# Two attention branches on one core: the second branch's steps in a new order, and a quarter of the denominators on ScalarE

### What does this kernel compute?

```python
xn = layernorm(x)
x = x + attn(xn) + ffn(xn)

# attn: 16 heads of 16; q, k, v from _yat_dense
attn = einsum('bqhd,bkhd->bhqk', q, k); sq = attn * attn
w = softmax(sq / (nsum - 2.0 * sq + EPS)); out = einsum('bhqk,bkhd->bqhd', w, v) @ wo + bo

# ffn: two layers over 32 windows of 128 rows, 8 heads of 64
h = shift_token(x); q, k, v = split(h @ wqkv)
q, k = rotary_xpos(l2norm(q) * qs, l2norm(k) * ksc)
x = x + local_attention(q, k, v) @ wo          # this window and the one before
h = layernorm(shift_token(x)) * lg + lb
a, g = split(h @ w1 + b1)
x = x + (a * gelu(g)) @ w2 + b2
```

### What does the change do?

The second branch's work keeps its 64 slots a window, but a window's norm and inner layer now lie in slots 2 to 28 of the next window's 64, beside that window's projections (65 periods in all; slots left over run after the last step). The slot of each step on each engine stands in a table. The rotation of q moves from VectorE to GpSimd; the norm's reciprocal root moves from GpSimd to VectorE, its application from VectorE to ScalarE; the shift by one row, a DMA before, is a matmul. All three projections go through one PSUM bank, the two key blocks of a window lie side by side, the constant 8 on q is folded into the table of the rotation, the bias of the last matmul becomes a row of its weights, and a layer's weights are loaded in three parts. In the first branch ScalarE makes the denominators of the last 512 of each 2048 columns.

```diff
+    def denominators(m):          # act_attend
+        n, j = divmod(m, 8)
+        d = w[n % NW][:, j * G:(j + 1) * G]
+        act.wait_ge(s["emptied"], SLOT["S", m] + 1)
+        act.activation(d, d, ACT.Identity, bias=t["pole"][:, :], scale=-1.5 * SHRINK).then_inc(s["last_denoms"], 1)
...
             square(*piece(st + SCORES))
+        if piece(st + SCORES - 1) and (st + SCORES) % 4 == 0:
+            denominators(st + SCORES - 1)
...
-        pool.wait_ge(s["emptied"], SLOT["S", 4 * k + 3] + 1)          # products
-        pool.tensor_scalar(d, d, -1.5 * SHRINK, POLE * SHRINK, ALU.mult, ALU.add).then_inc(s["denoms"], 1)
+        pool.wait_ge(s["emptied"], SLOT["S", 4 * k + 2] + 1)
+        pool.tensor_scalar(d[:, 0:HALF - G], d[:, 0:HALF - G], -1.5 * SHRINK, POLE * SHRINK, ALU.mult,
+                           ALU.add).then_inc(s["denoms"], 1)
         pool.wait_ge(s["denoms"], k + 1)
+        pool.wait_ge(s["last_denoms"], k + 1)
...
+PE_X_TURN, PE_K_DOT, PE_Q_DOT, PE_V_DOT, PE_Q_TURN, PE_K_TURN = 0, 4, 6, 8, 20, 24
+PE_SIMS, PE_S_TURN, PE_PV, PE_O_TURN, PE_WO, PE_SHIFT = (28, 36), (42, 46), (50, 52), 56, 58, 62
+PE_H_TURN, PE_GATES, PE_EARLY, PE_LATE, PE_DOWN = 5, (8, 10), (12, 13), (16, 18), (21, 22)
+ACT_XT, ACT_K, ACT_Q, ACT_V, ACT_QT, ACT_KT = 1, 5, 7, 9, 21, 25
+ACT_EXPS, ACT_ST, ACT_OT, ACT_NORM, ACT_HT, ACT_GELU = ((32, 33), (40, 41)), (43, 47), 57, 3, 6, 14
+DVE_SSQ, DVE_TOPS, DVE_SUMS, DVE_SCALE, DVE_X1 = 12, (32, 40), 45, 56, 62
+DVE_STATS, DVE_GATE_EARLY, DVE_GATE_LATE, DVE_X2 = 2, 20, 21, 26
+POOL_SEAM, POOL_ROPE, POOL_NORMS, POOL_Q, POOL_K = 0, 4, (13, 14), (15, 16, 17), (18, 19, 20, 21)
+SP_LOAD, SP_QKV, SP_WO, SP_MLP, SP_STORE = 0, 14, 60, 26, 28
...
+def periods():
+    for i in range(NWIN + 1):
+        for slot in range(SLOTS):
+            yield slot, i if i < NWIN else None, i - 1 if i else None
...
+    def rotate_q(i, step):          # pool_ffn; the same four operations left dve_ffn
+        if step == 0:
+            pool.wait_ge(s["sq_sums"], 2 * i + 2)
+            pool.wait_ge(s["roped"], i + 1)
+            pool.tensor_tensor(tq[:, :, 0:hf], q3[:, :, hf:FD], sinq[:, :, 0:hf], ALU.mult)
+            pool.tensor_tensor(tq[:, :, hf:FD], q3[:, :, 0:hf], sinq[:, :, hf:FD], ALU.mult).then_inc(s["q_swapped"], 1)
+        if step == 1:
+            pool.wait_ge(s["q_swapped"], i + 1)
+            pool.tensor_tensor(q3, q3, cosq, ALU.mult).then_inc(s["q_straight"], 1)
+        if step == 2:
+            pool.wait_ge(s["q_straight"], i + 1)
+            pool.tensor_tensor(qk[:, 0, :], qk[:, 0, :], tmp[:, 0, :], ALU.add).then_inc(s["q_rot"], 1)
...
+    def shift(i):          # pe_ffn, in place of the DMA
+        mm = pe.matmul(ps[1][:, 0:P], f["down1"][:, :], f["x1"][i % 2][:, P:D], start=True, stop=(w == 0))
+        if w:
+            mm = pe.matmul(ps[1][:, 0:P], f["corner"][:, :], f["x1"][(i + 1) % 2][:, P:D], start=False, stop=True)
...
+        newton(dve, f["lr"][:, :], f["mv"][:, 1:2], f["lt"][:, :], s["ln_rstd"], ROOT_OPS * j + 1)          # stats
...
+        act.activation(f["hn"][:, 0:P], f["x1"][j % 2][:, 0:P], ACT.Identity, bias=f["lm"][:, :], scale=f["lr"][:, :])          # norm
```

More of the change, by code:

```diff
@@ L79, in rsqrt_rounds, with newton @@
         pool.tensor_tensor(out, out, tmp, ALU.mult).then_inc(sem, 1)
+def newton(dve, out, half, tmp, sem, base):
+    dve.wait_ge(sem, base)
+    dve.tensor_scalar(out.bitcast(I32), half.bitcast(I32), -0.5, float(0x5F3759DF - (1 << 22) - (1 << 30)),
+                      ALU.mult, ALU.add).then_inc(sem, 1)
+    for k in range(3):
+        at = base + 1 + 3 * k
+        dve.wait_ge(sem, at)
+        dve.tensor_tensor(tmp, out, half, ALU.mult).then_inc(sem, 1)
+        dve.wait_ge(sem, at + 1)
+        dve.tensor_tensor(tmp, tmp, out, ALU.mult).then_inc(sem, 1)
+        dve.wait_ge(sem, at + 2)
+        dve.scalar_tensor_tensor(out=out, in0=tmp, scalar=1.5, in1=out, op0=ALU.add, op1=ALU.mult).then_inc(sem, 1)
 def power_of_constant(dve, t, out, alpha, log_c, sem):
@@ L593, in sp_attend @@
         next(ffn, None)
+    for _ in ffn:
+        pass
 def pe_attend(pe, const, t, s, ffn):
@@ L700, in keep_out @@
         act.activation(t["raw"][h % 2][:, tile, :], bank(("F", n))[:, 0:DH + 1], ACT.Copy).then_inc(s["emptied"], 1)
+    act.wait_ge(s["consts_set"], 4 + P // VW)
     for m in range(SCORES):
         square(*piece(m))
+        if m and m % 4 == 0:
+            denominators(m - 1)
     for st in range(STEPS):
@@ L944, in load_window @@
         sp.dma_start(f["rope0"][b][:, :, :], dram["rope"][w * P:(w + 1) * P, :, :]).then_inc(s[f"x_in{b}"], 16)
-    load_weights(0)
     load_window(0)
[L948 to L955, removed]
-            load_window(i + 1)
[L957 to L966, removed]
+    load_qkv(0)
@@ new lines, in sp_ffn @@
+    load_wo(0)
+    load_mlp(0)
+    for slot, i, j in periods():
+        if slot == SP_LOAD and i is not None and i + 1 < NWIN:
+            load_window(i + 1)
+        if slot == SP_QKV and i is not None and i % T == T - 1 and i + 1 < NWIN:
+            sp.wait_ge(s["v_dot"], i + 1)
+            sp.wait_ge(s["roped"], i + 1)
+            load_qkv(window(i + 1)[0])
+        if slot == SP_WO and i is not None and i % T == T - 1 and i + 1 < NWIN:
+            sp.wait_ge(s["proj"], i + 1)
+            load_wo(window(i + 1)[0])
+        if slot == SP_MLP and j is not None and j % T == T - 1 and j + 1 < NWIN:
+            sp.wait_ge(s["down"], j + 1)
+            load_mlp(window(j + 1)[0])
+        if slot == SP_STORE and j is not None:
+            l, w = window(j)
+            sp.wait_ge(s["x2"], j + 1)
+            sp.dma_start(x_out[l][w * P:(w + 1) * P, :], f["x2"][j % 2][:, :]).then_inc(s[f"stored{j % 2}"], 16)
@@ L967, in sp_ffn, with x_turn @@
         yield
 def pe_ffn(pe, const, f, s):
-    ident, ones, ps = const["ident"], const["ones"], f["ps"]
+    ident, ps = const["ident"], f["ps"]
     x, xT, wqkv, qk, qT, kT, sc, w1, hT = (f[k] for k in ("x", "xT", "wqkv", "qk", "qT", "kT", "s", "w1", "hT"))
+    def x_turn(i):
+        pe.wait_ge(s[f"x_in{i % 2}"], 32 * (i // 2 + 1))
+        if i:
+            pe.wait_ge(s["x1"], i)
+        for c in range(DC):
+            tr = pe.transpose(ps[0][:, c * P:(c + 1) * P], x[i % 2][:, c * P:(c + 1) * P], ident[:, :])
+        tr.then_inc(s["x_turned"], 1)
@@ new lines, in project, with k_dot @@
+    def project(i, part):
+        for c in range(DC):
+            src = xT[i % 2][:, 0, 1:P + 1] if c == 0 else xT[i % 2][:, 1, 0:P]
+            mm = pe.matmul(ps[0][:, :], src, wqkv[:, c, part * INNER:(part + 1) * INNER],
+                           start=(c == 0), stop=(c == DC - 1))
+        return mm
+    def k_dot(i):
+        l, w = window(i)
+        pe.wait_ge(s["xT"], i + 1)
+        pe.wait_ge(s["seam"], i + 1)
+        if w == 0:
+            pe.wait_ge(s["w_qkv"], QKV_LOADS * (l + 1))
+        project(i, 1).then_inc(s["k_dot"], 1)
@@ new lines, in q_dot, with v_dot, turn, q_turn @@
+    def q_dot(i):
+        pe.wait_ge(s["qk_squared"], 2 * i + 1)
+        project(i, 0).then_inc(s["q_dot"], 1)
+    def v_dot(i):
+        pe.wait_ge(s["qk_squared"], 2 * i + 2)
+        project(i, 2).then_inc(s["v_dot"], 1)
+    def turn(part):
+        for c in range(FH // 2):
+            tr = pe.transpose(ps[0][:, c * P:(c + 1) * P], qk[:, part, c * P:(c + 1) * P], ident[:, :])
+        tr.then_inc(s["qk_turned"], 1)
+    def q_turn(i):
+        pe.wait_ge(s["v_copied"], i + 1)
+        if i:
+            pe.wait_ge(s["gated"], NFC * (i - 1) + NFC - PER)
+        pe.wait_ge(s["q_rot"], i + 1)
+        turn(0)
@@ new lines, in k_turn, with sims @@
+    def k_turn(i):
+        pe.wait_ge(s["qk_T"], 2 * i + 1)
+        pe.wait_ge(s["k_rot"], i + 1)
+        turn(1)
+    def sims(i, hp):
+        w, b = window(i)[1], i % 2
+        cols = keys(w, b)
+        if hp == 0:
+            pe.wait_ge(s["qk_T"], 2 * i + 2)
+            if i:
+                pe.wait_ge(s["x2"], i)
+        else:
+            pe.wait_ge(s["exps"], FH * i + 4)
+        for out in ps:
+            pe.matmul(out[:, :].rearrange("p (c n) -> p c n", c=2)[:, :, cols], f["ident16"][:, :],
+                      f["mask"][:, b, cols].unsqueeze(1).broadcast_to([P, 2, cols.stop - cols.start]),
+                      start=True, stop=False, skip_group_check=True)
+        for c in range(2):
+            for e, out in enumerate(ps):
+                r = slice(e * FD, (e + 1) * FD)
+                k = kT[r, hp + c, :, :].rearrange("p u n -> p (u n)")[:, cols]
+                mm = pe.matmul(out[:, c * 2 * WINDOW + cols.start:c * 2 * WINDOW + cols.stop], qT[r, hp + c, :], k,
+                               start=False, stop=True, skip_group_check=True)
+        mm.then_inc(s["sims"], 1)
@@ new lines, in s_turn, with weigh @@
+    def s_turn(i, q0):
+        w, b = window(i)[1], i % 2
+        for q in (q0, q0 + 1):
+            if q == 0:
+                pe.wait_ge(s["exps"], FH * (i + 1))
+            elif q >= 2:
```

(270 more changed lines are left out.)

460 lines of the change are left out of this document (123 added, 337 removed).

### What did one profiled run look like?

How to read it: one execution, slowest core, us unless ns; L and a number is a source line. 1 busy time by engine, 2 the same in 40 slices (tenths; PEclk the granted TensorE clock), 3 DMA queues, 4 the chain that set the end, 5 groups by cost and what they waited for, 6 DMA issues and landing times.

```text
span 9236.8 us, 192003 instructions
## 1 busy us (share of the span) xinstructions
PE 7790.1 (84%) x71268; PEld 5079.6 (55%) x71268; DVE 7814.6 (85%) x12487; ACT 5996.0 (65%) x12536; POOL 7422.0 (80%) x6520
## 2 busy tenths in 40 slices
PE   5588888888888888888878888888888888888887
PEld 3255555555555555555555555555555555555555
DVE  7588888888888888888878888888888888888886
ACT  3366666666666666666656666666666666666665
POOL 4488888888888888888878888888888888888885
PEclk7699999999999999999999999999999999999999
DMA  3500000000000000000010000000000000000002
GB/s 92 160 12 7 15 5 15 7 7 14 7 15 6 15 7 5 15 7 15 6 33 7 5 15 7 13 7 8 13 7 15 5 15 8 7 14 7 8 5 79
DMA packets 321352, 164.93 MB, mean 18 GB/s; under 512 B 221582, under 2 KB 315300, under 8 KB 318372
## 3 DMA queue, kind: packets, MB, share of 16 engines
q1 hardware_dynamic: 320420, 152.65, 6.0%
HBM read 85.48 MB, written 62.91 MB: 16 GB/s over the span
## 4 chain that ended last, share of the span: by engine, by line
PE 55%; POOL 16%; ACT 14%; issue 7%; DMA 3%; DVE 3%; SPq 1%; ACTq 0%; POOLq 0%; DVEq 0%
PE rotating_ps L626 16%; PE rotating_ps L630 7%; PE out_ps L641 7%; PE rotating_ps L612 6%; ACT weights_T L690 4%; PE second_ps L977 4%; POOL pair L810 4%; ACT f_sim L1151 3%; DMA f_h_shift<-f_x 3%; POOL weights L806 3%; PE second_ps L1065 3%; PE second_ps L989 3%; ACT weights L678 2%; PE second_ps L1104 2%; POOL quad L812 2%
## 5 line engine op out<-in xcount | busy, mean ns | idle before, releaser
L690 ACT ACTIVATE weights_T<-rotating_ps 128x512 f32<-128x512 f32 x4096 | 2468.4, 603 | 2790.3 <-PE rotating_ps L630 2759.4
L678 ACT ACTIVATE weights<-rotating_ps,score_unit 128x512 f32<-128x512 f32 x4096 | 2841.6, 694 | 43.5 <-PE rotating_ps L612 43.5
L806 POOL TENSOR_SCALAR weights<-weights 128x2048 f32<-128x2048 f32 x1024 | 1972.5, 1926 | 1010.8 <-ACT weights L678 523.4
L626 PE MATMUL rotating_ps<-ident,weights 128*128 128x128 f32 x16384 | 2665.8, 287 | 128.1 <-ACT weights_T L690 106.5
L810 POOL TENSOR_TENSOR pair<-weights 128x1024 f32<-128x1024 f32 x1024 | 2443.8, 2387 | 85.4
L626 PEld LDWEIGHTS rotating_ps<-ident,weights 128*128 128x128 f32 x16384 | 1937.3, 146 | 790.2 <-ACT weights_T L690 289.1
L725 DVE RECIPROCAL inverse_ps<-oct 128x256 f32<-128x256 f32 x1024 | 1801.7, 1759 | 151.4 <-POOL oct L816 66.3
L752 DVE CUSTOM_DVE_ANT_1 weights<-weights,inverse_ps,row_top 128x1024 f32<-128x1024 f32 x1536 | 1900.3, 1237 | 16.2 <-issue 0.3
L612 PE MATMUL rotating_ps<-k_stack,q_stack 128*128 128x512 bf16 x4096 | 1604.2, 392 | 27.2 <-DMA q_stack<-scratch_qstack 24.3
L630 PE MATMUL rotating_ps<-top_row,minus_ones 128*128 128x512 bf16 x4096 | 1593.4, 389 | 0.0
L742 DVE TENSOR_TENSOR inverse_ps<-inverse_ps,pair 128x512 f32<-128x512 f32 x2048 | 1425.4, 696 | 121.6 <-DVE row_top L752 3.3
(11 more groups left out here) (203 smaller groups left out, 8110.9 us busy)
## 6 DMA issues: line engine op xcount, KB each, us to landing
scratch_qstack<-part SPq DMA_DIRECT2D x128, 128.0 KB
scratch_kstack<-part SPq DMA_DIRECT2D x128, 128.0 KB
k_stack<-scratch_kstack SPq DMA_DIRECT2D x16, 1024.0 KB, 5.3
q_stack<-scratch_qstack SPq DMA_DIRECT2D x512, 32.0 KB, 1.8
scratch_values<-values SPq DMA_DIRECT2D x16, 512.0 KB, 7.4
head_values<-scratch_values SPq DMA_DIRECT2D x16, 512.0 KB, 6.3
f_rope_in<-in_rope SPq DMA_DIRECT2D x64, 128.0 KB, 2.2
x_tiles<-in_x SPq DMA_DIRECT2D x8, 512.0 KB, 7.5
```

Source lines behind the costliest of these rows:

```text
L626: pe.matmul(out[:, j * P:(j + 1) * P], w[n % NW][:, c * P:(c + 1) * P], const["ident"][:, :], start=(j == 0), stop=False, is_transpose=Tru ...
L678: act.activation(w[n % NW][:, j * G:(j + 1) * G], bank(("S", 8 * n + j))[:, :], ACT.Square, scale=keep["unit"][:, tile, h:h + 1]).then_inc ...
L690: act.activation(pt[m % NPT][:, :], bank(("T", m))[:, :], ACT.Exp).then_inc(s["emptied"], 1)
L806: pool.tensor_scalar(d, d, -1.5 * SHRINK, POLE * SHRINK, ALU.mult, ALU.add).then_inc(s["denoms"], 1)
```

### How long did it take before?

| | |
|---|---|
| Median of three | 9253.29 us |
| The profiled execution's own time | 9238.5 us |
| Its span | 9236.8 us |
| TensorE busy | 7790.1 us (84%) |
| VectorE busy | 7814.6 us (85%) |
| GpSimd busy | 7422.0 us (80%) |
| ScalarE busy | 5996.0 us (65%) |
| Mean granted TensorE clock | 0.938 |

### What did the forecast say?

With no engine full, holes in TensorE's in-order stream were taken to set the pace. From 9253 us, minus 210 (k), 230 (clock) and 80 (gelu, exponentials), plus 20 (tail), gave 8753, said as 8750 us, between 8500 and 8980.

### Faster or slower?

The kernel now needs 5.1% less time.

The changed kernel takes 8784.39 us (median of four, 8782.19 to 8792.55) where the kernel before takes 9258.57 us (median of four): a ratio of 0.949, interval 0.947 to 0.9509, or 474 us less. The profiled execution has a span of 8790.8 us, 446 us less than before.

A forecast was written before the change was run, and what follows sets the result against it.

The forecast's parts named there:

- The wait for k: TensorE's turn of k waiting for GpSimd's rotation, 424.8 us over 64 windows: half stays as two shorter waits, minus 210 us.
- The clock: TensorE's granted clock falling behind the turn of k, priced at 330 us in all: shorter holes give minus 230.
- The gelu and the exponentials: TensorE's waits for the gelu (135.2 us) and the exponentials (117.4 us): shrink by a third, minus 80 us.
- ScalarE's crowded first slots: Slower side: TensorE's three banks wait for ScalarE's 1024 added operations, 617 us, giving about 9370 us; chance of slower 0.06.
- GpSimd's relief: GpSimd loses a quarter of 1972.5 us of denominators, mostly off the path and partly spent again on q's rotation.
- The tail: The last window's inner layer runs after the first branch has ended: plus 20 us.
- VectorE as the next limit: VectorE, busy 853 us of 1000, keeps most of its work and becomes the next limit; nothing more counted.

### Why the time came out as forecast, and which steps did not

The forecast was 8750 us, between 8500 and 8980; the time is 8784 us. That the sum held so closely is in part luck. It took 290 us off for three waits of TensorE, which fell by 598 us. It had nothing for other waits that fell by 336 us, and no term for a new wait of 537 us. And it took 230 us off for the clock, of which less came.

**The main cause.** The kernel is faster because the new slots of the second branch take waits out of TensorE's in-order program. Over all matmuls of the second branch TensorE's waits fell from 981 to 137 us; three of them alone (for the rotated k, for the gelu, for the exponentials) fell from 677 to 79 us. A new wait in front of the first branch's scores took 536 us of that back, and TensorE's idle time as a whole fell from 1447 to 1048 us. That the layout does it, and not ScalarE's denominators, was tested: with the denominators put back on GpSimd the kernel still took 0.9529 of the time before, against 0.949 with them. The denominators alone, on the kernel before, made it 4.1% slower.

**The wait for k: half was forecast to stay, and almost none did.** The prediction took 210 us off for it. It fell from 424.8 to 10.4 us with the turn of q counted in, 414 us. With the turn of k three slots earlier 346 us of it came back and the ratio rose from 0.949 to 0.9778. So the mechanism, a hole of TensorE that is paid for the most part (267 of 343 us), was right, and the size was off by half. GpSimd does end k's rotation late, at 5024.9 us in the window that was read; but TensorE asks for it at 5025.2 us, just after.

**The clock: 230 us forecast, much less seen.** The clock's fall behind the turn of k was priced at 330 us, and 230 of them were to come back with shorter holes. TensorE's busy time fell by 48 us only. Priced as the prediction did it, over all time and not busy time alone, the loss is (1 - 0.938) x 9236.8 = 573 us over the span before and (1 - 0.949) x 8790.8 = 448 us now, 124 us less. Two things were wrong in this step. The price counted the stretches' idle time: by TensorE's busy time in them, 0.18 x 2.34 + 0.46 x 6.47, the fall costs 3.4 us a window, an estimate of 218 us in all. And the fall behind the turn of k is gone, but others came: the granted clock was 0.57 behind a hole of 3.89 us at the norm and 0.79 behind one of 4.28 us at the gelu. With the norm's root rewritten, the fall at the norm is gone too.

**The gelu and the exponentials: a third forecast to go, 80 us.** The two waits fell from 252.6 to 68.1 us, by 185. For the exponentials (117.4 to 66.5) this is a gain. The gelu's wait (135.2 to 1.6 at the inner layer) moved and grew: TensorE now stands at the scores instead, 63 times for about 4.28 us, 270 us in all, because ScalarE empties no bank while it loads tables and makes the gelu. So the step was wrong for the gelu.

**The new wait, which the sum had not.** 536.8 us of TensorE in front of the scores. The prediction named ScalarE's crowded first slots only as the way to a slower kernel, and priced it by ScalarE's added denominators at 617 us. They took 741 us (724 ns each, not the 603 of a copy out of PSUM), but the wait is not theirs: with the denominators back on GpSimd it was 556.9 us. Half of it is the gelu's, and 200 us went away when VectorE's reciprocal root was rewritten. This root, which the change moved to VectorE, consists of two-tensor operations on one element, which stood up to 2218 ns behind GpSimd's denominators and products, while ScalarE waited for them (254.8 us) and TensorE for ScalarE. With the same operations in a form with one tensor and a scalar by pointer the kernel took 0.9149 of the time before, so this one detail of the change cost 3.4%, two thirds as much as the whole change gained.

The trace of the kernel before had a sign of it, in VectorE's rotation of q. The product L1208 and the sum L1210 have one shape, and both read two tensors in SBUF. Over the 64 windows the product took 673 to 691 ns and the sum 691 to 2280 ns, 2270 at the median. In the window shown the sum begins while GpSimd's denominators (L806) run; the product began before them, and they took 2.30 us, against 1.90 us at the median:

```profile
5095.34 0.68 DVE L1208 TENSOR_TENSOR f_shared<-f_shared,f_rope 128x512 f32<-128x512 f32 x1
5095.49 2.30 POOL L806 TENSOR_SCALAR weights<-weights 128x2048 f32<-128x2048 f32 x1
5096.05 2.28 DVE L1210 TENSOR_TENSOR f_shared<-f_shared 128x512 f32<-128x512 f32 x1
```

In the Trainium skill, the page "SBUF — State Buffer", section "Who interferes with whom", says that a VectorE instruction with two SBUF inputs contends with a GpSimd instruction that reads SBUF, and that the one that comes second blocks until the first is done. This trace agrees: 0.16 us became 2.21 us, ending within 0.02 us of GpSimd's product. The Trainium skill's page "DVE: scalar operands, raw-bit mode, write accounting and state across instructions", section "Scalar operands", says that a scalar by pointer does not take up the second tensor stream; the run agrees, with 212 to 217 ns for each operation of the root.

**GpSimd's relief: forecast as mostly off the path, and so it was.** GpSimd's busy time fell by 427 us, and the denominators on ScalarE are worth about 0.4% of the time before, between nothing and 0.8%. GpSimd's first product now waits for ScalarE's part of them (369.4 us in the changed kernel).

**The tail: 20 us forecast.** The second branch's last sum starts at 8726.3 us, the first branch's last operation of VectorE at 8717.9 us; the tail is some 8 us.

**VectorE as the next limit** was right as far as it went: it is 92% busy in the steady stretch, and the chain that ended last runs 34% over it (3% before). But 268 us of its busy time were standing, which went with the root rewritten.

What stays open is why the denominators slow the old layout by as much as 4.1%, how much of the gain of the rewritten root comes straight from VectorE's shorter busy time, and how much of the remaining scores' wait, 336 us with the root rewritten, a later or split gelu would give back.

### What carries over to other kernels?

When engines run in order, price a change of layout by the holes in the pacing engine's stream, each at most of its length (267 of 343 us here), and then ask of every operation that was moved what its new engine's neighbours will wait for. An operation moved to VectorE should be counted with its operand form: in this kernel two tensors in SBUF beside a busy GpSimd cost up to what GpSimd's running operation had left, with one element per partition too. Before taking work off a busy engine, look whether the engine that gets it hands over in order: ScalarE's denominators made GpSimd wait instead of work.

### What did the runs show of the hardware?

- An operation on one element per partition took 159 to 2218 ns on VectorE with two tensors in SBUF, and 212 to 217 ns with one tensor and a scalar by pointer.
- With two tensors in SBUF on VectorE, the operation that began second stood: 0.16 us became 2.21 us behind GpSimd's product, and GpSimd's denominators took 2.30 us in place of 1.90 us when VectorE's product had begun just before them.
- GpSimd's product of two 128x1024 tensors took 2364 ns, its one-input operation on 128x1536 took 1477 ns; ScalarE made 128x512 denominators from SBUF in 724 ns, where a copy of that size out of PSUM took 599 ns.
- One gelu round costs ScalarE two table loads of 1283 ns beside 1.63 us of work.
